# The last attention layer in halves: projections split by chunk, 1/sums multiplied in at the last sum

**Profile.** How to read it: one execution, slowest core, us unless ns; L and a number is a source line. 1 busy time by engine, 2 the same in 40 slices (tenths; PEclk the granted TensorE clock), 3 DMA queues, 4 the chain that set the end, 5 groups by cost and what they waited for, 6 DMA issues and landing times.

```text
span 444.4 us, 8058 instructions; the slowest of 8 cores (438.8 to 444.4 us)
## 1 busy us (share of the span) xinstructions
PE 413.2 (93%) x2911; PEld 360.7 (81%) x2911; DVE 256.6 (58%) x576; ACT 228.0 (51%) x561; POOL 77.5 (17%) x127
## 2 busy tenths in 40 slices
PE   3799999999996999999999999999889989899896
PEld 2779899998995898989999889988558977666884
DVE  3566666665675565766656656555773443885321
ACT  4554554554565355544555546545673352995210
POOL 2021242231422031522314220001003001000000
PEclk9999999999997999999999999999999999999999
DMA  8998443364344053433533242898502699400200
GB/s 228 328 322 279 143 142 120 141 215 142 120 146 162 24 168 143 138 124 119 191 114 124 96 151 70 285 272 243 191 1 97 124 313 315 140 2 7 91 1 21
DMA packets 14118, 67.25 MB, mean 151 GB/s; under 512 B 1592, under 2 KB 1944, under 8 KB 7552
## 3 DMA queue, kind: packets, MB, share of 16 engines
q1 hardware_dynamic: 9634, 58.77, 40.5%
q10 hardware_dynamic: 4446, 7.97, 5.8%
HBM read 66.50 MB, written 0.23 MB: 150 GB/s over the span
## 4 chain that ended last, share of the span: by engine, by line
PE 81%; ACT 7%; DMA 5%; DVE 5%; issue 2%; SPq 0%; ACTq 0%; DVEq 0%
PE bank_proj L245 12%; PE bank_proj L247 12%; PE bank_proj L246 12%; PE bank_proj L546 6%; PE bank_o L576 5%; DMA raw<-in_block 5%; PE bank_x L245 3%; ACT ps L1000 3%; PE bank_x L246 3%; PE bank_x L247 3%; PE bank_proj L489 3%; PE bank_o L609 2%; PE bank_s L609 2%; PE bank_t L563 2%; PE bank_s L245 2%
## 5 line engine op out<-in xcount | busy, mean ns | idle before, releaser
L1094 DVE TENSOR_TENSOR piece_low<-raw,piece_high 128x512 fp32r<-128x512 f32 x100 | 70.5, 727 | 18.6 <-ACT piece_high L846 18.6
L1470 POOL TENSOR_SCALAR p<-p,rinv 112x376 f32<-112x376 f32 x32 | 39.3, 1228 | 186.5 <-DVE rinv L1187 186.5
L846 ACT CAST piece_high<-raw 128x512 fp32r<-128x512 f32 x100 | 59.0, 618 | 10.8 <-DMA raw<-in_block 10.8
L245 PE MATMUL bank_proj<-ctxT_high,piece_high 128*128 128x376 f32 (+1 forms) x144 | 50.1, 348 | 3.1 <-DVE piece_low L1094 3.1
L246 PE MATMUL bank_proj<-ctxT_low,piece_high 128*128 128x376 f32 (+1 forms) x144 | 49.7, 345 | 0.0
L247 PE MATMUL bank_proj<-ctxT_high,piece_low 128*128 128x376 f32 (+1 forms) x144 | 49.7, 345 | 0.0
L245 PE MATMUL bank_proj<-vblock_high,ctxT_high 128*126 128x512 f32 (+1 forms) x120 | 46.0, 383 | 0.0
L247 PE MATMUL bank_proj<-vblock_high,ctxT_low 128*126 128x512 f32 (+1 forms) x120 | 45.9, 383 | 0.0
L246 PE MATMUL bank_proj<-vblock_low,ctxT_high 128*126 128x512 f32 (+1 forms) x120 | 45.8, 381 | 0.0
L882 ACT ACTIVATE kT_high<-bank_proj,cols 128x375 fp32r<-128x375 f32 x32 | 18.3, 572 | 45.8 <-PE bank_proj L247 45.8
L1094 DVE TENSOR_TENSOR vblock_low<-raw,vblock_high 128x512 fp32r<-128x512 f32 x38 | 31.9, 848 | 11.5 <-ACT vblock_high L846 11.5
(11 more groups left out here) (211 smaller groups left out, 854.9 us busy)
## 6 DMA issues: line engine op xcount, KB each, us to landing
raw<-in_block SPq DMA_DIRECT2D x34, 1024.0 KB, 6.1
qraw<-in_qw ACTq DMA_DIRECT2D x29, 256.0 KB, 4.1
raw<-in_m0up SPq DMA_DIRECT2D x4, 1024.0 KB, 5.9
raw<-in_m1up SPq DMA_DIRECT2D x4, 1024.0 KB, 10.8
row<-in_rows SPq DMA_DIRECT2D x8, 224.0 KB, 15.0
raw<-in_l1q SPq DMA_DIRECT2D x1, 1024.0 KB, 7.9
raw<-in_l1kl SPq DMA_DIRECT2D x1, 1024.0 KB, 10.3
raw<-in_l1o SPq DMA_DIRECT2D x1, 1024.0 KB, 10.2
```

The source lines that it names most:

```text
L245: pe.matmul(out, sh, mh, start=first, stop=False)
L846: nc.scalar.copy(split_piece(u)[0], raw_piece(u)).then_inc(w_high, 1)
L1094: nc.vector.tensor_tensor(low, raw_piece(u), high, ALU.subtract).then_inc(w_split, 1)
L1470: nc.gpsimd.tensor_scalar(p[:, n % 2, 0:SKB], p[:, n % 2, 0:SKB], rinv[:, n % 2:n % 2 + 1], None, ALU.mult).then_inc(p_normed, 1)
```

**Timings so far.**

| what | value |
|---|---|
| time, median of 3 runs | 445.05 us (444.45 to 445.36) |
| profiled execution | 446.37 us, span of its slowest core (6) 444.4 us |
| granted TensorE clock of the cores | 0.987 to 0.995 of full speed |
| PE busy over the span | 413.2 us (93%) |
| chain that ended last | PE 81%, ACT 7%, DMA 5%, DVE 5%, issue 2% |
| normalised x written, first matmul of L3Q | 412.01, 414.08 us |
| L3T starts, scores start | 418.62, 423.73 us |
| row maximum, exponentials start | 426.11, 426.69 us |
| turning of p starts, L3C starts | 428.05, 429.14 us |
| L3Y starts, last sum starts | 432.75, 437.30 us |
| last addition on VectorE, store issued | 441.02, 441.80 us |

**Task.**

```python
# end of layer 2 (per batch element, x: 112 x 512)
x = out + hidden_state
mu, var = jnp.mean(x, axis=-1, keepdims=True), jnp.var(x, axis=-1, keepdims=True)
h_english = (x - mu) * jax.lax.rsqrt(var + EPS) * gamma + beta
# layer 3 (h_lojban: the context, 375 x 512; all weights 512 x 512)
q = jnp.einsum('blh,oh->blo', h_english, w_q)
k = jnp.einsum('bsh,oh->bso', h_lojban, w_k)
v = jnp.einsum('bsh,oh->bso', h_lojban, w_v)
scores = jnp.einsum('blh,bsh->bls', q, k) / jnp.sqrt(jnp.float32(h))
probs = jax.nn.softmax(scores, axis=-1)
context = jnp.einsum('bls,bsh->blh', probs, v)
delta = jnp.einsum('blh,oh->blo', context, w_o)
return h_english + alpha * delta
```

**Modification.** Five things change, all at the end of the program:

- The normalised x is written in two halves of 256 columns, each turned as it comes; ScalarE waits for the first two turned chunks, VectorE for all.
- L3Q, L3T and L3Y become `halves`: chunk pairs of the input in the outer loop, so the first 8 of 16 matmuls need half of the input alone; output chunks 0 and 1 go to one bank and 2 and 3 to another, each with its own signal. L3C has the same two banks, with the key tile in the outer loop. Every half is copied out by itself (224 columns); of L3C and L3Y VectorE takes the first, ScalarE the second.
- The probabilities are turned unscaled, as soon as the exponentials are there, to three banks, and copied out by ScalarE, VectorE, ScalarE. 1 / sums is multiplied by alpha and goes into the last addition.
- The last sum is made in two halves of 256 output columns in two banks, with two additions and two stores.
- The counts of `busy` matmuls change: 11 and 2 around the turning (8 and 3 before), none between the projections (2, 5, 2, 2, 2), 5 in the softmax (7).

```diff
@@ -183,7 +183,7 @@
 load_name = lambda i: STREAM[i] if isinstance(STREAM[i], str) else f"block{i}"
 
 UNITS = {u: i for i, u in enumerate(u for u in ORDER if u[0] in ("V", "K", "Q", "L1V"))}
-for _u in [("L1K", i) for i in range(C)] + ["L2K", "L2V", "L3Q", "L3T", "L3C", "L3Y"]:
+for _u in [("L1K", i) for i in range(C)] + ["L2K", "L2V"]:
     UNITS[_u] = len(UNITS)
 NBANK = 3
...
@@ -382,6 +386,12 @@
         turn_banks, up_banks = (tbank, sbank[1]), (obank, sbank[0])
         score_banks = (*proj, sbank[0])
         lat_banks = (tbank, sbank[1], obank)
+
+
+        q3_banks, t3_banks, pt3_banks = (proj[0], proj[1]), (proj[2], obank), (tbank, sbank[1], proj[0])
+        c3_banks, y3_banks, o3_banks = (proj[1], proj[2]), (obank, tbank), (xbank, sbank[1])
+        half3 = lambda h: slice(2 * h * SQ, 2 * (h + 1) * SQ)
+        side = lambda h: slice(h * D // 2, (h + 1) * D // 2)
 
         NORM_COLS = 2 * H0
         K2_COLS = NORM_COLS + 4 * C
@@ -417,8 +427,7 @@
 
 
         PLAIN_READ = {"ctxT": (ctx_split, C), "l1o": (sum_done, 1), "l2o": (sum_done, 2)}
-        for name, unit in (("l3q", "L3Q"), ("l3k", "L3T")):
-            PLAIN_READ[name] = proj_done, UNITS[unit] + 1
+        PLAIN_READ["l3q"], PLAIN_READ["l3k"] = (q3_done, 2), (t3_done, 2)
         for name, l, unit in (("l1q", "1", ("Q", C - 1)), ("l1kl", "1", ("KL", C - 1)), ("l2q", "2", ("Q", C - 1))):
             PLAIN_READ[name] = small[l]["lat_done"], LAT[l].index(unit) + 1
         for m in range(2):
@@ -463,9 +472,10 @@
 
                     if i in after:
                         after[i]()
-                sp.wait_ge(y_done, 1)
-                sp.dma_start(out, y[:, :]).then_inc(stored, 16)
-                sp.wait_ge(stored, 16)
+                for h in range(2):
+                    sp.wait_ge(y_done, h + 1)
+                    sp.dma_start(out[:, side(h)], y[:, side(h)]).then_inc(stored, 16)
+                sp.wait_ge(stored, 32)
 
 
             @block.tensor
@@ -480,22 +490,20 @@
                     pe.wait_ge(turn_act, n + 1)
                     pe.wait_ge(turn_dve, n + 1)
 
-                def dense(u, name, src):
+                def halves(name, src, ready, to, done):
+
+
+
 
                     loaded(pe, name)
-                    bank_turn(pe, u)
-                    for i in range(C):
-                        for k in range(C):
-                            mm = pe.matmul(unit_bank(u)[:, i * SQ:(i + 1) * SQ], plain(name, k, i * P, P), src(k),
-                                           start=(k == 0), stop=(k == C - 1))
-                    mm.then_inc(proj_done, 1)
-
-                def dense_rows(name, src, done):
-
-                    loaded(pe, name)
-                    for k in range(C):
-                        mm = pe.matmul(xbank[0:SQ, :], src(k), plain(name, k, 0, D), start=(k == 0), stop=(k == C - 1))
-                    mm.then_inc(done, 1)
+                    for h in range(2):
+                        ready(h)
+                        for i in range(C):
+                            for k in (2 * h, 2 * h + 1):
+                                mm = pe.matmul(to[i // 2][:, (i % 2) * SQ:(i % 2 + 1) * SQ], plain(name, k, i * P, P),
+                                               src(k), start=(k == 0 and i % 2 == 0), stop=(k == C - 1 and i % 2 == 1))
+                            if h and i % 2:
+                                mm.then_inc(done, 1)
 
                 feature = lambda k: featT[:, k, :]
                 feature_parts = lambda k: fs.at(slice(None), k)
@@ -795,41 +803,53 @@
                 attend(SMALL["2"], keys2, lambda i, t, r: v2[:, i % 2, t, band(r)], "l2o")
 
 
-                busy(8, sbank[0])
-                pe.wait_ge(ln_normed, 5)
-                turn(6, xn)
-                busy(3, sbank[0])
-                features_ready(6)
-                dense("L3Q", "l3q", feature)
-                busy(2, obank)
-                unit_out(pe, "L3Q")
-                dense("L3T", "l3k", lambda k: qf[:, 0, k * SQ:(k + 1) * SQ])
-                busy(5, obank)
-                pe.wait_ge(t3_split, 1)
+                busy(11, sbank[0])
+                pe.wait_ge(ln_half, 1)
+                for i in range(C):
+                    if i == 2:
+                        pe.wait_ge(ln_normed, 5)
+                    mm = pe.transpose(turn_bank(i), xn[:, i * P:(i + 1) * P], ident[0:SQ, 0:SQ])
+                    if i == 1:
+                        mm.then_inc(turned_half, 1)
+                mm.then_inc(turned, 1)
+                busy(2, sbank[0])
+                halves("l3q", feature, lambda h: pe.wait_ge(turn_dve if h else turn_act, 7), q3_banks, q3_done)
+                halves("l3k", lambda k: qf[:, 0, k * SQ:(k + 1) * SQ], lambda h: pe.wait_ge(q3_out, h + 1), t3_banks,
+                       t3_done)
                 for k in range(C):
+                    if k % 2 == 0:
+                        pe.wait_ge(t3_split, k // 2 + 1)
                     mm = products(pe, sbank[0][0:SQ, 0:SKP], qs.at(slice(None), 0, slice(k * SQ, (k + 1) * SQ)),
                                   c.at(slice(None), k), k == 0, k == C - 1)
                 mm.then_inc(s3_done, 1)
-                busy(7, obank)
-                pe.wait_ge(p3_normed, 1)
+                busy(5, xbank)
+                pe.wait_ge(e3_done, 1)
                 for t in range(KT):
-                    mm = pe.transpose(tbank[0:KW, t * SQ:(t + 1) * SQ], p3[:, t * KW:(t + 1) * KW], ident[0:SQ, 0:SQ])
-                mm.then_inc(pt3_done, 1)
-                busy(2, obank)
+                    pe.transpose(pt3_banks[t][0:KW, 0:SQ], p3[:, t * KW:(t + 1) * KW], ident[0:SQ, 0:SQ]
+                                 ).then_inc(pt3_done, 1)
                 loaded(pe, "ctxR")
-                pe.wait_ge(pt3_out, 1)
-                bank_turn(pe, "L3C")
-                for i in range(C):
-                    for t in range(KT):
-                        mm = pe.matmul(unit_bank("L3C")[:, i * SQ:(i + 1) * SQ], plain("ctxR", t, i * P, P)[0:KW, :],
-                                       pt3[0:KW, 0, t, :], start=(t == 0), stop=(t == KT - 1))
-                mm.then_inc(proj_done, 1)
-                busy(2, obank)
-                unit_out(pe, "L3C")
-                dense("L3Y", "l3v", lambda k: qf[:, 1, k * SQ:(k + 1) * SQ])
-                busy(2, obank)
-                unit_out(pe, "L3Y")
-                dense_rows("l3o", lambda k: qf[:, 0, k * SQ:(k + 1) * SQ], sum_done)
+                for t in range(KT):
+                    if t == 1:
+                        pe.wait_ge(pt3_dve, 1)
+                    else:
+                        pe.wait_ge(pt3_act, t // 2 + 1)
+                    for i in range(C):
+                        mm = pe.matmul(c3_banks[i // 2][:, (i % 2) * SQ:(i % 2 + 1) * SQ],
+                                       plain("ctxR", t, i * P, P)[0:KW, :], pt3[0:KW, 0, t, :], start=(t == 0 and i % 2 == 0),
+                                       stop=(t == KT - 1 and i % 2 == 1))
+                        if t == KT - 1 and i % 2:
+                            mm.then_inc(c3_done, 1)
+                halves("l3v", lambda k: qf[:, 1, k * SQ:(k + 1) * SQ], lambda h: pe.wait_ge(c3_act if h else c3_dve, 1), y3_banks,
+                       y3_done)
+                loaded(pe, "l3o")
+                for h in range(2):
+                    pe.wait_ge(y3_act if h else y3_dve, 1)
+                    for i in range(2):
+                        for k in (2 * h, 2 * h + 1):
+                            mm = pe.matmul(o3_banks[i][0:SQ, 0:D // 2], qf[:, 0, k * SQ:(k + 1) * SQ],
+                                           plain("l3o", k, i * D // 2, D // 2), start=(k == 0), stop=(k == C - 1))
+                        if h:
+                            mm.then_inc(o3_done, 1)
 
 
             @block.scalar
@@ -1066,15 +1086,24 @@
                 prepare(ACT.Exp)
 
 
-                turn_out(6, *affine_norm)
-                unit_done(act, "L3T")
-                nc.scalar.copy(qs.high[:, 0, :], unit_bank("L3T")[:, 0:TOK]).then_inc(t3_high, 1)
+                act.wait_ge(turned_half, 1)
+                for i in range(2):
+                    step = nc.scalar.activation(featT[:, i, :], turn_bank(i), ACT.Identity, scale=col("l2_gamma", i),
+                                                bias=col("l2_beta", i))
+                step.then_inc(turn_act, 1)
+                for h in range(2):
+                    act.wait_ge(t3_done, h + 1)
+                    nc.scalar.copy(qs.high[:, 0, half3(h)], t3_banks[h][:, 0:2 * SQ]).then_inc(t3_high, 1)
                 act.wait_ge(n3_done, 1)
                 nc.scalar.activation(p3[:, 1:SKB], sbank[0][0:SQ, 1:SKB], ACT.Exp, bias=n3[:, :], accum_out=s3[:, :]
                                      ).then_inc(e3_done, 1)
-                act.wait_ge(pt3_done, 1)
-                nc.scalar.copy(pt3[0:KW, 0, 0:KT, :], tbank[0:KW, 0:KT * SQ].rearrange("p (t q) -> p t q", q=SQ)
```

(62 more changed lines are left out.)

**Effect.** New time over old: 0.9877, so faster.

| | before | after |
|---|---|---|
| time, median of 4 executions | 445.21 us (444.45 to 445.52) | 439.72 us (439.01 to 439.98) |
| ratio | | 0.9877, 95% interval 0.9859 to 0.9894 |
| profiled execution | 446.37 us, core 6, span 444.4 us | 439.01 us, core 0, span 437.1 us |
| layer 3, on all 8 cores | 32.92 to 33.16 us | 27.39 to 27.49 us |

"Layer 3" is the length from the square root of the last normalisation (ScalarE, `dev`) to the end of the core's span. It is the same on all cores within 0.25 us, so it is a better ruler than the spans, which also hold where each core stood when it came to layer 3. In some executions, of the kernel before and of others, the cores of a die ran at a lower clock and took some per cent longer; those are left out of all medians and ratios.

The account below looks back on a forecast made before the run. Layer 3, a serial chain of TensorE work and copies in the last 32 us, was taken to bound the kernel. Its terms summed to 5.1 us less, giving 440.0 us, between 439.0 and 441.2 us.

Parts of the forecast that it names:

- scaling of p: In layer 3's softmax: taking the scaling off the path saves 0.43 us, with reciprocal and handover 0.65 us.
- break between L3Q and L3T: TensorE's wait between these projections: 0.64 us copy and about 0.25 us more, 0.9 us saved.
- break between L3T and the scores: Wait ahead of the scores: 0.54 and 0.64 us for cast and subtraction, about 0.3 us more, 1.4 us saved.
- turning p in three tiles: Turning of the probabilities ahead of L3C: about 0.35 us saved.
- break between L3C and L3Y: Wait ahead of L3Y: the first half comes only 0.45 us early, so 0.65 us saved.
- break between L3Y and the last sum: Wait ahead of the last sum: 0.85 us saved.
- last addition and store by halves: End of the program: addition and store in halves save 0.3 us together.
- The halved turning: Turning of x ahead of L3Q: brings nothing, since ScalarE sits in a table load and dummy activation.
- The way to a slower kernel: Alternating accumulation order makes 112-column matmuls 0.06 us dearer on some 120 records: 7 us lost, 447 us; slower given 0.02.

**Why the prediction was right.**

**The main cause is shown.** Layer 3 is a serial chain at the end of the program, in which TensorE stopped after every projection until all 448 columns were copied out. The change took 5.5 us from it: from the square root of the last normalisation to the end, 32.92 to 33.16 us on the eight cores before, 27.39 to 27.49 us after. Half of that is the copy of each second half, which now runs beside the first matmuls of the next stage: with the new kernel changed only so that TensorE waits for both halves before it starts each stage, 2.8 us came back (442.73 us, layer 3 at 30.3 us). Another 1.0 us is the copy of each first half, which runs beside the last matmuls of its own stage, in that kernel too. The remaining terms are the scaling of p taken off the path (0.65 us), p turned in three tiles (0.34 us), and the end by halves (0.6 us). The 2.8 us, the scaling and the end (together with the turning of x) were each measured by a run; the 1.0 and the 0.34 us are readings of the traces.

**Bound and path.** The prediction said that what shortens this chain shortens the kernel, and nothing else. The time fell by 5.49 us and the chain by 5.5 us. The profiled executions differ by more, 444.4 against 437.1 us of span, since the slowest core also came to layer 3 at 409.65 us instead of 411.48; that part is how late the last core came: with the new kernel's code changed only inside layer 3, the latest core of other profiled executions came to it at 410.1 to 411.3 us.

**The sum, by terms**, forecast and measured (the slowest cores of both profiles):

| term | forecast | measured |
|---|---|---|
| break between L3Q and L3T | 0.9 | 0.91 |
| break between L3T and the scores | 1.4 | 1.40 |
| scaling of p | 0.65 | 0.66 |
| turning p in three tiles | 0.35 | 0.34 |
| break between L3C and L3Y | 0.65 | 0.57 |
| break between L3Y and the last sum | 0.85 | 0.92 |
| last addition and store by halves | 0.3 | 0.68 |
| sum | 5.1 | 5.48 |

The estimate under most of these held well enough: a copy of 224 columns was put at 0.43 us, between 112 and 448 columns, and took 0.39 us on VectorE and 0.35 us on ScalarE. Where a copy is hidden its exact length does not enter the sum. The two breaks in the table that missed by 0.08 us too much and 0.07 us too little cancel each other, which is luck; ahead of L3Y a handover of 0.13 us stayed. The scaling alone, put into the kernel before, shortened the chain by the same 0.65 us, so this term does not hang on the others.

**The term that was mis-sized is the end.** The prediction gave 0.3 us to the last addition and the store together, without a working; that is about what the addition alone gave. The addition went from 0.75 to 0.48 us (0.27 us). The store of 224 KB landed 2.3 us after its issue, each of two of 112 KB after 1.9 us in the median, the first of them issued while the last sum still ran. With the first and last parts made whole again in the new kernel, layer 3 took 0.9 us more (440.90 us), and 0.47 us of it lay between the end of the addition and the end of the span (0.35 us between the profiles before and after the change). This term is why layer 3 gained 5.5 us and not the forecast 5.1; the time came out at 439.72 us where 440.0 us was forecast.

**The halved turning.** The prediction said that it brings nothing, as ScalarE sits in a table load until the turned chunks are there anyway. This held for the start of L3Q (2.60 us after the square root before, 2.61 us after), but as the sum of two small things. ScalarE's copies do sit behind a table load of 1.28 us and a dummy activation of 0.20 us. The Trainium skill, page "ScalarE: Activation LUTs", section "What ACT_TABLE_LOAD costs", puts the load at about 1283 ns, which the trace bears out; the drain that it adds for a switch does not show as a wait here: the load started 0.02 us after the square root, and the next activation 0.01 us after the load. Yet ScalarE finished its two chunks 0.09 us earlier (2.46 us after the start of the square root, not 2.55), and TensorE took 0.14 us instead of 0.04 us to start after it. With the turning whole in the new kernel L3Q started at 2.69 us, so the halves are worth 0.08 us there; "nothing" was right by two small effects that cancel, and not only by the reason given.

**The way to a slower kernel did not come.** The prediction's strongest rival was that matmuls in alternating order of accumulation cost more, 7 us in all. The 32 records of L3Q took 3.80 us in the new order against 3.83 us, and with the old loop order put back in the three projections the time was the same (439.70 us) and layer 3 about 0.15 us longer. This run also says what the prediction left open: the chunk loop outside is hardly needed. It is enough that a producer signals its first half early and that a consumer waits for one half at a time. In all of these kernels each half has its own bank. That agrees with the Trainium skill, page "PSUM — Partial Sum Buffer", section "Summary: rules for kernel authors", which has the reader of PSUM on a different bank (or at least a different quadrant) than the matmul that runs; no run here put both on one bank.

**The identity matmuls.** Sixteen fewer of them in layer 3 of the kernel before (and three more ahead of the turning) gave no gain: 445.99 against 445.74 us, ratio 1.0015 (1.0003 to 1.0028). So leaving them out explains none of the result. It may have cost a little there: one core had a lower mean clock than any before in five of ten executions. What they would do in the new kernel was not tried.

**What to carry to other kernels.**

In a serial chain of small layers, cut each result in two, with a bank, a signal and a copy for each half, and let every consumer wait for one half at a time: the copy of the first half then runs under the rest of its producer, that of the second under the first half of its consumer. (The runs here tried the halves' waits and the loop order, not two halves in one bank.) Add up the copies in the chain of waits, and check for each that the first half's copy takes no longer than the producer's remaining matmuls; here cast and subtraction fitted with 0.06 us to spare. Factors of a row (1 / sums, alpha) belong at the last operation that reads the rows, and a store that ends the program was worth halving too (0.35 to 0.47 us). Matmuls that only fill waits could go where the waits went; where the waits stayed, leaving them out gained nothing.

**What the runs showed of the hardware that was not expected.**

- **The clock can fall within layer 3 when the waits are left empty.** With 16 identity matmuls fewer in the kernel before, core 5's L3C took 4.33 us instead of 2.90, at a mean granted clock of 0.64. Ahead of it TensorE had been idle for nearly all of 0.7 us and 1.3 us before and after L3T, and busy for 1.55 us of the 3.0 us of the softmax. The clock still stood at 1.00 through the first microsecond of L3C, fell to 0.50 while TensorE worked, stayed there for the rest of L3C and the 0.2 us behind it, and rose while TensorE was idle; L3Y ran at full clock. The seven other cores had the same waits and kept 2.90 us, and so did all eight cores of the new kernel, and of the one that waits for both halves (breaks of 0.53 to 0.86 us). In five of the ten executions one core's mean clock over the program was 0.981 to 0.985, and in none of twenty of the kernel before was one below 0.987. The Trainium skill, page "TensorE: Matmul & The Clock Gate", section "What's actually happening", has two states, 1.2 and 2.4 GHz, by how busy the engine was lately; the trace agrees, with 0.50 and 1.00 as its two levels and a change that comes after the idle time and not in it. Why one core fell and seven did not is open.
- **A handover to TensorE cost 0.04 us in some places and 0.14 us in others**, whichever engine was waited for: 0.04 us before the scores, the turning of p and the other projections and the last sum of the kernel before, with identity matmuls in the waits or without; 0.12 to 0.14 us before L3C in both kernels and before all of the new kernel's projections that had to wait. In the code one difference goes with it at every one of these places: where it took the longer time, a wait that was already met (for the weights) stands ahead of the wait that held TensorE; elsewhere the wait that held it comes first or stands alone. No run swapped the two, so this is not shown to be the cause. If it is, swapping them is worth about 0.1 us each ahead of L3Q, L3C and L3Y (an estimate from 0.14 - 0.04 us).
- **Layer 3 has the same length on all cores within 0.25 us, while the cores came to it up to 5.8 us apart** (405.64 to 411.48 us before). Measured from a landmark in the trace, changes of 0.15 us and 0.65 us were plain that the times of whole executions could not tell from nothing.
- **With one store of 224 KB the odd cores ended later.** In the kernel before, layer 3 took 33.08 to 33.16 us on cores 1, 3, 5 and 7 and 32.92 to 32.98 us on the others; with two stores of 112 KB the eight lay within 0.1 us (27.39 to 27.49 us). The difference is behind the issue of the store: 2.8 us to the end on core 1, 2.6 us on core 6. Why is open.
